# Row maxima turned by a product with a rounded identity, and ranks counted with rounded operands

**Profile.** The page is one execution under the profiler, slowest core; times in us unless marked ns, Lnnn a source line. Parts: engine busy times, 40 slices in busy tenths (PEclk is TensorE's granted clock), DMA queues, the critical chain, the costliest instruction groups (busy, mean ns, idle before and its releaser), DMA issues.

```text
span 1130.4 us, 18998 instructions
## 1 busy us (share of the span) xinstructions
PE 1038.0 (92%) x6037; PEld 570.7 (50%) x6037; DVE 719.2 (64%) x1297; ACT 605.3 (54%) x958; POOL 708.8 (63%) x514
## 2 busy tenths in 40 slices
PE   2699999999999999999999999999999997877495
PEld 1355555555545554545455554454455443367495
DVE  2466666676767586667666766676667788135574
ACT  3156555665556645664566457645665444446263
POOL 6246656676577657765777567855675566346364
PEclk9699999999999999999999999999999999989698
DMA  4222223222332223222322232223222321374573
GB/s 130 44 48 58 58 58 77 59 58 58 77 86 58 56 60 96 58 58 54 99 50 58 67 96 58 58 58 85 68 59 57 87 77 39 101 214 128 180 222 94
DMA packets 79823, 90.68 MB, mean 80 GB/s; under 512 B 36442, under 2 KB 54878, under 8 KB 79728
## 3 DMA queue, kind: packets, MB, share of 16 engines
q1 hardware_dynamic: 76432, 81.01, 28.7%
q0 software_dynamic: 3296, 8.46, 2.0%
HBM read 44.83 MB, written 11.49 MB: 50 GB/s over the span
## 4 chain that ended last, share of the span: by engine, by line
PE 72%; POOL 7%; ACT 6%; issue 5%; SPq 4%; DVE 3%; DMA 2%; POOLq 0%; DVEq 0%; ACTq 0%
PE bank L1136 19%; PE st_ps L1119 8%; PE bank L1151 5%; PE bank L1160 5%; PE mx_ps L1096 5%; PE st_ps L1123 4%; PE st_ps L1121 4%; PE st_ps L1125 4%; PE bank L1062 2%; PE bank L1064 2%; PE bank L1063 2%; PE bank L1088 2%; POOL rows L610 2%; ACT probs L721 2%; PE bank L1108 2%
## 5 line engine op out<-in xcount | busy, mean ns | idle before, releaser
L889 DVE TENSOR_REDUCE mxp<-mx_ps 128x2 f32<-128x1024 f32 x256 | 313.0, 1223 | 262.5 <-PE mx_ps L1096 262.2
L570 POOL TENSOR_TENSOR psums<-probs 128x1024 f32<-128x1024 f32 x128 | 308.0, 2406 | 207.2 <-PE bank L1151 178.5
L721 ACT ACTIVATE probs<-st_ps 128x1024 f32<-128x1024 f32 x256 | 261.7, 1022 | 279.1 <-PE st_ps L1125 279.0
L1136 PE MATMUL bank<-probs,vals 128*64 128x512 f32 x1024 | 250.8, 611 | 0.0
L565 POOL TENSOR_TENSOR qk<-rope_c,rope_w 128x1024 f32<-128x1024 f32 x64 | 152.5, 2382 | 27.1 <-DMA rope_w<-rope_s 27.0
L1119 PE MATMUL st_ps<-qk_hi,qk_lo 64*128 64x512 f32 x512 | 128.0, 497 | 9.6 <-ACT probs L721 9.6
L1119 PEld LDWEIGHTS st_ps<-qk_hi,qk_lo 64*128 64x128 f32 x512 | 47.8, 183 | 150.8 <-issue 135.7
L577 POOL TENSOR_TENSOR onorm<-osb,rden 128x512 f32<-128x512 f32 x64 | 82.7, 1292 | 62.1 <-PE bank L1160 62.1
L1136 PEld LDWEIGHTS bank<-probs,vals 128*64 128x64 f32 x1024 | 62.6, 137 | 111.5 <-issue 107.1
L1096 PE MATMUL mx_ps<-qk_hi 64*128 64x512 f32 x512 | 103.2, 399 | 13.9 <-DVE mxp L889 10.1
L876 DVE TENSOR_TENSOR rope_s<-bank,cs 128x512 f32<-128x512 f32 x128 | 87.8, 686 | 41.7 <-PE bank L1064 41.6
(11 more groups left out here) (160 smaller groups left out, 1460.5 us busy)
## 6 DMA issues: line engine op xcount, KB each, us to landing
rope_w<-rope_s SPq DMA_DIRECT2D x256, 128.0 KB, 2.4
rden<-rden_row SPq DMA_DIRECT2D x128, 128.0 KB, 2.9
vals<-in_w1x SPq DMA_DIRECT2D x39, 259.0 KB, 3.0
rows_in<-rows SPq DMA_DIRECT2D x39, 194.0 KB, 2.9
xraw<-in_x SPq DMA_DIRECT2D x8, 256.0 KB, 3.0
xq<-in_x SPq DMA_DIRECT2D x8, 256.0 KB, 3.0
w2s<-in_w2t SPq DMA_DIRECT2D x8, 256.0 KB, 3.3
rows<-fill SPq DMA_DIRECT2D x9, 194.0 KB, 2.4
```

The costliest lines, as they stand in the source:

```text
L570: g.tensor_tensor(psums[:, half, :, :], probs[:, n % 2, 2 * half, :, :], probs[:, n % 2, 2 * half + 1, :, :], ALU.add).then_inc(pool_sum, 1)
L721: a.activation(probs[:, n % 2, kt, :, :], st_ps[:, :, :], ACT.Exp, scale=SCALE).then_inc(exp_done, 1)
L889: v.tensor_reduce(mxp[:, j % 2, qt, 0:P:DH], mx_ps[:, :, :], AX.X, ALU.max).then_inc(max_read, 1)
L1136: ins = t_.matmul(o_ps[halves(h), :], vals[:, b % 2, kt, c0:c0 + DH], probs[:, n % 2, kt, h, :], start=(kt == 0), stop=(kt == KT - 1))
```

**Starting point.**

- time, median of 3 (lowest to highest): 1134.5 us (1133.16 to 1137.84)
- the profiled execution's own time: 1132.13 us
- its span in the trace: 1130.4 us
- its mean granted TensorE clock: 0.97
- TensorE matmul busy: 1038.0 us, 92% of the span
- VectorE / ScalarE / GpSimd busy: 719.2 / 605.3 / 708.8 us
- share of the chain that ended last: TensorE / GpSimd / ScalarE: 72% / 7% / 6%

**Reference program.**

```python
# attention, B=8, N=512, D=128, 16 heads of 64
dots = jnp.einsum('bhqd,bhkd->bhqk', q, k) * SCALE
attn = jax.nn.softmax(dots, axis=-1)      # subtracts each row's maximum over k
out = jnp.einsum('bhqk,bhkd->bhqd', attn, v)
# expert layer, E=8
assign = jnp.argmax(x @ centroids.T, axis=1)
order = jnp.argsort(assign)               # stable: a token's place = base of its expert + its rank there
```

**Patch.**

`mxp`, the identity, the matrices of ones and of the upper triangle and the one-hot choices `ohz` become fp32r (rounded) tiles. `turn_max` issues an ordinary matmul with `mxp` as weights and `ident_r` as the moving operand. `ranks` multiplies rounded operands. The two memsets at the start become products of the identity with zero, since they must write rounded tiles; `upper` moves into `xst`; ScalarE and VectorE each make one more rounded copy at the start.

```diff
-        upper = keep("upper", [P, P])
+        ident_r = keep("ident_r", [P, P], F32R)
+        upper_r = keep("upper_r", [P, P], F32R)
...
-        ohz = keep("ohz", [P, 2 * KT + 1, E])
+        ohz = keep("ohz", [P, 2 * KT + 1, E], F32R)
...
-        mxp = at("mxp", [P, 2, KT, P])
+        mxp = at("mxp", [P, 2, KT, P], F32R)
...
+        upper = xst[:, 0:P]
...
             act.wait_ge(s_gconst, 1)
+            a.activation(ident_r[:, :], ident[:, :], ACT.Copy)
             a.activation(ones_r[:, :], ones[:, :], ACT.Copy).then_inc(s_onesr, 1)
...
-            v.memset(mxp[:, :, :, :], 0.0)
-            v.memset(ohz[:, :, :], 0.0)
+            dve.wait_ge(s_gconst, 1)
+            v.tensor_scalar(mxp[:, :, :, :].rearrange("p a k q -> p (a k) q"), under(ident[:, :], 2 * KT), 0.0, None, ALU.mult)
+            v.tensor_scalar(ohz[:, :, :].rearrange("p t e -> p (t e)"), ident[:, 0:(2 * KT + 1) * E], 0.0, None, ALU.mult)
             stats_x(1)
...
+            v.tensor_copy(upper_r[:, :], upper[:, :]).then_inc(s_upper, 1)
...
                 for k in range(KT):
-                    ins = t_.transpose(scr1[:, k * P:(k + 1) * P], mxp[:, j % 2, k, :], ident[:, :])
+                    ins = t_.matmul(scr1[:, k * P:(k + 1) * P], mxp[:, j % 2, k, :], ident_r[:, :], start=True, stop=True)
...
                 pe.wait_ge(q_oh, b + 1)
+                pe.wait_ge(s_upper, 1)
                 flat = ohz[:, :, :].rearrange("p t e -> p (t e)")
                 for d in range(KT + 1):
-                    ins = t_.matmul(scr1[:, 0:(KT + 1) * E], (ones if d else upper)[:, :], flat[:, (KT - d) * E:(2 * KT + 1 - d) * E],
+                    ins = t_.matmul(scr1[:, 0:(KT + 1) * E], (ones_r if d else upper_r)[:, :], flat[:, (KT - d) * E:(2 * KT + 1 - d) * E],
                                     start=(d == 0), stop=(d == KT))
```

More of the change, by code:

```diff
@@ L260, in sandwich_program @@
         s_onesr = sem("s_onesr")
+        s_upper = sem("s_upper")
         s_gconst = sem("s_gconst")
@@ L927, in place @@
                 v.tensor_tensor(base[:, :], base[:, :], rk[:, KT, :], ALU.add)
-                link(v.tensor_tensor(rb[:, :, :], ra[:, :, :], oh[:, :, :], ALU.mult))
+                link(v.tensor_tensor(rb[:, :, :], ra[:, :, :], oh.bitcast(F32), ALU.mult))
                 link(v.tensor_reduce(first[:, :], rb[:, :, :], AX.X, ALU.add))
```

**Outcome.** About level: a run takes 0.23% less time than it did.

| | before | changed |
|---|---|---|
| median of 15 runs | 1134.43 us | 1131.45 us (1130.36 to 1134.53) |
| ratio | | 0.9977, 95% interval 0.9968 to 0.9986 |
| the profiled execution's own time | 1132.13 us | 1133.53 us |
| its span | 1130.4 us | 1131.8 us |

The kernel is 3.0 us (0.23%) faster, by the interval 1.6 to 3.6 us; 6.4 us were forecast. The two profiled executions lie the other way round: that of before is 2.3 us under its median, that of after 2.1 us over its own. So their spans say nothing, but their steps can be compared: a plain step (one without ranks) takes 13.90 us in the three profiles whose turns behind the first are fp32, and 13.88 us in the four whose turns are rounded, to 0.01 us.

What follows compares the result with a forecast made beforehand. TensorE was taken to bound the kernel, busy 92% of the span; 2.5 us from turns and 4.8 us from ranks, a fifth of that lost in waits, less start copies, gave about 6 us less: 1128 us, 1114 to 1150 eight times in ten.

Steps and rivals of the forecast that it cites:

- the two terms that were named: Rounded turns on TensorE, 64 x 0.04 = 2.5 us less, and rounded rank products, 8 x 0.6 = 4.8 us less before waits.
- the ranks: Rank products on TensorE: ten fp32 records a batch become five, about 0.6 us less each, 8 x 0.6 = 4.8 us.
- The fifth: Share of the ranks' 4.8 us gain said to fall where TensorE would wait anyway.
- the turns' 2.5 us, 64 times 0.04 us: Four rounded turns a pair on TensorE's chain estimated at 0.40 us in place of 0.44, over 64 pairs.
- the 0.11 us read for a record with its own weights: Closest spacing of TensorE records with new fp32 weights; if rounded loads cost the same, the turns gain nothing.
- the return as a wait: Part of any gain in the turns returns as a wait for the exponentials; 0.49 us idle seen behind one turn.
- the extra copies: Copies at the kernel's start, said to cost a few tenths of a microsecond on engines that mostly wait there.
- The strongest way to a slower kernel: Short rounded products cost the fp32 price: turns 0.94 us a pair, ranks gain nothing, about 1160 us; slower by over 0.5% 0.25.

**Why the prediction was half right.**

The forecast was 6.4 us less, 1128 us; 3.0 us less were measured, 1131.45 us. The direction held and the main cause is one of the two terms that were named, but the sum is twice too large.

**Main cause: the ranks, whose products became half as many records.** The five products a batch that count how many earlier tokens chose each expert were ten records (TensorE's entries in the trace) in fp32 and are five rounded, and the step that holds them went from 15.14 to 14.58 us. With the ranks alone rounded the kernel took 1130.50 us beside 1134.61, ratio 0.9965 (0.9953 to 0.9977). The forecast had 0.6 us for each of eight batches, a fifth of it lost in waits, 3.8 us; with the ranks alone rounded, six batches' steps show 3.5 us. This term had the right size. The fifth was an estimate without a row; what the ranks of the last two batches bring can't be read, as they lie behind the compared steps, where the time differs from profile to profile.

**The step that failed: the turns' 2.5 us, 64 times 0.04 us.** The price of four turns came true: they were put at 0.40 us of the chain in place of 0.44, and they take 0.39. That was in part luck, as no row gave the 0.40; the 0.11 us read for a record with its own weights gave no gain. What failed is the step from the price to the gain: the whole 0.04 us was counted for each of 64 pairs, and the return as a wait, which was named, was given no number. A plain step went from 13.90 to 13.88 us only. Half of the 0.04 us is lost right behind the turn: from its scores to the next ones pass 3.24 us where 3.22 passed before (the reason stays open). And in 13 of the 64 pairs the scores behind the turn wait for ScalarE's exponentials anyway; in six of these 0.04 us less turn is 0.04 us more wait. Over 56 steps the turns alone gain 1.05 us. In the time even these don't show: with the turns alone rounded the kernel took 1134.95 us beside 1134.61, ratio 1.0002 (0.9987 to 1.0016), an interval that rules out 2.5 us less and can't tell 1 us from none. So of the 2.5 us the steps show 1 and the time none, and the whole change isn't shown to be better than its half with the ranks.

**The start.** It was said that the extra copies there cost a few tenths on engines that mostly wait. The copies of ScalarE did cost nothing: from the start of the normalisation to ScalarE's next operation of the first batch are 2.90 us before and 2.91 after. But in the profile of the changed kernel the third pair's turn comes 3.2 us late. 0.6 us of it is there at 51 us, 0.4 of that at the first projection already, behind a load of weights whose copy started at 7.09 in place of 6.71 us. Another 1.0 us arose from 51 us to the first turn, and 1.6 us behind that turn: in both stretches the changed kernel's 512-column products came 0.43 us apart, as at 1.2 GHz, where some (ahead of the turn) or nearly all (behind it) had come 0.23 us apart before, as at 2.4 GHz. The part ahead of the first turn can't come from its form. For the part behind it that is open: in all five kernels whose first turns were rounded the full rate came for good at 63 to 66 us, in the three whose first turns were fp32 at 59 to 62, but with only the first pair's turns put back to fp32 the kernel took 1131.25 us (ratio to before 0.9968, 0.9955 to 0.9981), with only those rounded 1133.10 us (0.9981, 0.9969 to 0.9993), and these intervals overlap.

**What stays open in the sum.** The steps of the compared stretch gain 4.3 us, the median 3.0 (1.6 to 3.6). By these figures 1.3 us are lost outside these steps, at the start or in the part behind the pairs, which takes 168.6 to 171.9 us in the eight profiles; where it is lost isn't shown.

**What limited the turns.** That records with new weights come no closer than about 0.11 us, however few their columns, was the reason why the turns were expected to gain little. It held: eight more rounded products of 32 columns a pair cost 0.10 us each, like those of 128, and the kernel took 1176.87 us with them, in one run. The Trainium skill, on its page "TensorE: Matmul & The Clock Gate", section "LDWEIGHTS (loading the stationary operand)", has the time of a load go by the columns of the weights, about P / 1.2 ns for P columns; an estimate from it is 107 ns for 128. This trace agrees, with 0.10 us from record to record.

**The strongest way to a slower kernel**, that short rounded products run at the fp32 price of two records each, is refuted by the rows: 256 records of rounded turns for 256 turns, 0.39 us for four.

**What to carry to other kernels.**

Where each product brings its own 128 columns of weights and moves few columns, count records and not columns: rounding operands pays where it turns two fp32 records into one, and hardly where an fp32 transpose is one record already. A saving of a few hundredths of a microsecond in a step is to be read from the starts of successive steps, not from the instruction's own row, since neighbours and waits take part of it. When two changes come together, time each alone: here the ranks alone measured 4.0 us less and both together 3.0 us less.

**What was not expected of the hardware.**

- A small operation of GpSimd (128x4) takes 0.63 us in place of 0.23 while VectorE multiplies 128x1024 fp32 elements from SBUF into a rounded tile; beside VectorE's memset of the same tile (0.91 us) it took 0.23. So it was in all profiles: 0.58 to 0.63 us in the five where the product ran beside it, 0.23 us in the two with the memset and in the one where the product had been moved ahead.
- The instant from which TensorE stays at its full clock differs by up to 7 us between kernels that issue nearly the same work (59.1 to 66.1 us), and before it the clock rises and falls: in the profile of the kernel before it was full at 49 to 52 us and half at 53 to 58. From 51 to 81 us the changed kernel's profile lost 2.6 us against that of before, nearly as much as the whole change is worth. In the changed kernel's profile the granted clock of this first stretch reads 1.00 although its products are 0.43 us apart; there the spacing is the better witness.
